# Windowed attention and MLP with a depthwise convolution: hidden tiles on four banks, third head's copy moved up in ScalarE's order

### What does this kernel compute?

```python
# x: (16, 112, 112, 96) float32; windows of 7x7, shift 3, 3 heads of 32
xn = layer_norm(x); wins = windows(roll(xn, (-3, -3)))          # 49 tokens each
q, k, v = heads(wins @ qkv_w + qkv_b)
attn = softmax(q * scale @ k.T + rel_bias + mask)
x = x + roll(unwindow((attn @ v) @ proj_w + proj_b), (3, 3))
y = layer_norm(x)
x = x + gelu(y @ fc1_w + fc1_b) @ fc2_w + fc2_b                 # hidden 384
# second layer: relu, 3x3 depthwise convolution, 1x1 convolution, affine of a batch norm
y = conv_depthwise(relu(x), dw_kernel) + dw_bias
out = batch_norm(y @ pw_kernel + pw_bias)
```

### Which lines change?

The six hidden tiles used banks 2, 4, 1, 2, 4, 1, and each of the last three waited for the gelu three tiles back. They now use 2, 4, 1, 0, 2, 4: the fourth waits for no gelu, the fifth for the first, the sixth for the second. The weighing's odd half, which wrote bank 0, writes bank 7. On ScalarE the copy of the third head's probabilities moves from behind the third gelu to ahead of the second.

```diff
+HIDDEN_BANKS = (2, 4, 1, 0, 2, 4)
+WEIGHED = (5, 7)
@@ TensorE: hidden(t, parts)
                     elif i == 2:
                         pe.wait_ge(xt_ready, nth(t + 2, 2, 1))
-                    elif i > 2:
-                        pe.wait_ge(h_ready, nth(t - 1, 6, i - 3))
+                    elif i > 3:
+                        pe.wait_ge(h_ready, nth(t - 1, 6, i - 4))
                     rows, tokens = slice(m * 128, (m + 1) * 128), slice(first * PT_, (first + n) * PT_)
-                    to = bank[(2, 4, 1)[m]][:, 0:n * PT_]
+                    to = bank[HIDDEN_BANKS[i]][:, 0:n * PT_]
@@ TensorE: weigh_one
-                return pe.matmul(bank[(5, 0)[odd]][h * HD:(h + 1) * HD, at:at + NT],
+                return pe.matmul(bank[WEIGHED[odd]][h * HD:(h + 1) * HD, at:at + NT],
@@ ScalarE: gelus
-                    act.activation(hT[:, m, first * PT_:(first + n) * PT_], bank[(2, 4, 1)[m]][:, 0:n * PT_],
+                    act.activation(hT[:, m, first * PT_:(first + n) * PT_], bank[HIDDEN_BANKS[i]][:, 0:n * PT_],
@@ ScalarE: attention_out
-                    src = bank[(5, 0)[odd]][0:C, 0:HALF].rearrange("p (w j r) -> p j w r", w=PAIRS, j=WS)
+                    src = bank[WEIGHED[odd]][0:C, 0:HALF].rearrange("p (w j r) -> p j w r", w=PAIRS, j=WS)
@@ ScalarE: the step
                     gelus(t + 1, range(0, 1))
                     probs_turned(t + 1, 0)
                     probs_turned(t + 1, 1)
+                    probs_turned(t + 1, 2)
                     gelus(t + 1, range(1, MC))
-                    probs_turned(t + 1, 2)
                     gelus(t + 1, range(MC, MC + 1))
                     gelus(t + 1, range(MC + 1, MC + 2))
                     attention_out(t + 1)
```

### What does the profiler show before the change?

How to read it: one execution, slowest core, us unless ns; L and a number is a source line. 1 busy time by engine, 2 the same in 40 slices (tenths; PEclk the granted TensorE clock), 3 DMA queues, 4 the chain that set the end, 5 groups by cost and what they waited for, 6 DMA issues and landing times.

```text
span 765.1 us, 29587 instructions; the slowest of 8 cores (763.2 to 765.1 us)
## 1 busy us (share of the span) xinstructions
PE 678.1 (89%) x10392; PEld 507.6 (66%) x10392; DVE 651.6 (85%) x1685; ACT 554.3 (72%) x1284; POOL 366.8 (48%) x332
## 2 busy tenths in 40 slices
PE   4779999999999989999999999999999999998794
PEld 2466667776766766676676667667766766676563
DVE  6667488898888889888889988888999999988986
ACT  1557878877777887777788777778877777787551
POOL 2744444554653455464445545544564554434410
PEclk9979999999999999999999999999999999999798
DMA  3101001011111101111110111111011111000001
GB/s 94 28 24 29 28 24 38 29 44 43 32 41 39 39 28 45 43 28 45 38 40 28 44 44 31 41 39 40 28 43 44 43 30 39 24 28 28 23 20 53
DMA packets 18346, 28.05 MB, mean 37 GB/s; under 512 B 5196, under 2 KB 11244, under 8 KB 18204
## 3 DMA queue, kind: packets, MB, share of 16 engines
q1 hardware_dynamic: 17916, 25.47, 11.7%
q10 hardware_dynamic: 288, 0.70, 0.3%
HBM read 10.52 MB, written 9.63 MB: 26 GB/s over the span
## 4 chain that ended last, share of the span: by engine, by line
PE 31%; ACT 26%; issue 18%; DVE 15%; POOL 7%; ACTq 1%; DMA 1%; DVEq 0%; SPq 0%; POOLq 0%
PE psum L498 8%; POOL rstd L1327 7%; PE psum L552 5%; DVE stats L1090 4%; PE psum L645 4%; ACT L852 4%; ACT probT L793 4%; ACT hT L784 4%; PE psum L490 3%; ACT x1n L763 2%; ACT qk L725 2%; ACT vw L742 2%; DVE x L1194 2%; DVE acc L1071 2%; PE psum L514 2%
## 5 line engine op out<-in xcount | busy, mean ns | idle before, releaser
L1071 DVE SCALAR_TENSOR_TENSOR acc<-ymap,channel_pack,acc 96x784 f32<-96x784 f32 (+3 forms) x331 | 276.7, 837 | 13.0 <-DVE acc L1071 0.5
L1327 POOL TENSOR_TENSOR rstd<-squares,minus_half 112x7 f32<-112x7 f32 x64 | 133.3, 2082 | 314.5 <-DVE squares L1114 314.5
L498 PE MATMUL psum<-hT,lane_pack 128*96 128x336 f32 (+1 forms) x384 | 141.9, 492 | 0.0
L490 PE MATMUL psum<-x1T_high,w_high 128*128 128x448 f32 (+1 forms) x192 | 77.0, 401 | 35.1 <-ACT hT L784 20.9
L784 ACT ACTIVATE hT<-psum,bfc 128x448 f32<-128x448 f32 (+1 forms) x192 | 104.2, 575 | 3.4 <-PE psum L492 3.2
L1318 POOL TENSOR_TENSOR prob<-prob,srec 128x392 f32<-128x392 f32 x96 | 81.6, 851 | 29.2 <-DVE srec L1044 25.4
L1308 POOL TENSOR_TENSOR prob<-prob,smax 128x392 f32<-128x392 f32 x96 | 84.5, 895 | 14.3 <-DVE smax L1028 11.6
L1194 DVE TENSOR_TENSOR x<-psum,x_in 112x384 f32<-112x384 f32 x64 | 32.4, 507 | 54.9 <-PE psum L645 53.9
L498 PEld LDWEIGHTS psum<-hT,lane_pack 128*96 128x96 f32 x384 | 56.0, 163 | 29.9 <-issue 14.6
L763 ACT ACTIVATE x1n<-x,rstd 112x96 f32<-112x96 f32 x128 | 37.5, 363 | 48.7 <-POOL rstd L1327 48.7
L490 PEld LDWEIGHTS psum<-x1T_high,w_high 128*128 128x128 f32 x192 | 36.4, 190 | 54.6 <-issue 51.1
(11 more groups left out here) (122 smaller groups left out, 1424.7 us busy)
## 6 DMA issues: line engine op xcount, KB each, us to landing
out<-o_tile SPq DMA_DIRECT2D x31, 294.0 KB, 2.8
x_in<-x SPq DMA_DIRECT2D x32, 275.6 KB
k<-qk SPq DMA_DIRECT2D x64, 49.0 KB, 1.9
ymap<-ymap SPq DMA_DIRECT2D x32, 85.5 KB, 2.1
x_in<-x SPq DMA_DIRECT2D x32, 10.5 KB
x_in<-x SPq DMA_DIRECT2D x32, 7.9 KB
channel_pack<-by_channel ACTq DMA_DIRECT2D x1, 440.5 KB, 3.1
lane_pack<-by_lane ACTq DMA_DIRECT2D x1, 245.5 KB, 4.7
```

The lines of the kernel that those rows point to most:

```text
L490: pe.matmul(to, w1_high[:, rows], x1T_high[:, tokens], start=True, stop=False)
L498: return pe.matmul(y_tiles[:, first:first + n], w2[:, m, :], hT[:, m, first * PT_:(first + n) * PT_].rearrange("p (j x) -> p j x", j=n), s ...
L1071: last = dve.scalar_tensor_tensor(out=dst, in0=src, scalar=taps[:, i:i + 1], in1=dst, op0=ALU.mult, op1=ALU.add)
L1327: pool.tensor_tensor(b["rstd"][:], b["squares"][:], minus_half[0:PT_], ALU.pow)\
```

### How fast was the old version?

| | |
|---|---|
| time, median of 3 | 768.14 us |
| the profiled execution | 766.94 us |
| its span on the profiled core | 765.1 us |
| spans of the eight cores | 763.2 to 765.1 us |
| PE, TensorE's matmuls, busy | 678.1 us (89%) |
| DVE, VectorE, busy | 651.6 us (85%) |
| ACT, ScalarE, busy | 554.3 us (72%) |
| POOL, GpSimd, busy | 366.8 us (48%) |
| chain that ended last, by engine | PE 31%, ACT 26%, issue 18%, DVE 15%, POOL 7% |
| first matmul of a hidden tile (L490), idle before it | 35.1 us, of which 20.9 us ended by a gelu (L784) |

### What was expected?

ScalarE's order ahead of the weighing was taken to pace each strip: 31 x 0.9 = 28 us gained, less 2 us for strips where VectorE becomes the bound, so 768 - 26 = 742 us, range 736 to 754.

### Did it help?

New time over old: 0.9625, so faster.

The changed kernel takes 739.5 us (median of 4 runs) against 767.81 us of the kernel before: ratio 0.9625, 95% interval 0.9611 to 0.9639, 28.3 us less. The profiled execution took 738.49 us, with spans of 732.4 to 736.6 us on the eight cores. The granted clock, 0.973 to 0.983 over the cores, is that of before (0.975 to 0.982).

The account below looks back on a forecast made before the run.

Parts of the forecast that it names:

- ScalarE's order sets the pace: In each of 32 strips, ScalarE's gelus and probability copies set when TensorE may weigh; third copy moves to about 413.2-413.7.
- both halves act together: With the third copy earlier, the fifth hidden tile needs only the first gelu, so TensorE runs tiles four and five back to back.
- The size of the step, 0.9 us: TensorE weighs at about 413.95 instead of 414.87: 0.67 us gelu stall plus 0.23 us copy wait, 0.9 us earlier.
- the copy of the attention's output would not come to hold up the projection: On ScalarE, now behind two gelus, it starts some 0.25 us before 416.05, ends near 416.7, ahead of the projection at 417.4.
- the step comes through: VectorE waits 1.8 us a strip for the projection, so the whole 0.9 us shortens the strip: 31 x 0.9 = 28 us.
- VectorE takes some of it back: VectorE keeps about 0.9 us of wait, almost none in short-wait strips (0.98 us); 2 us taken off where it becomes the bound.
- The way to the other side: Third head turned later in other strips, ScalarE stands on the moved copy: 771 us; slower by over 0.3% given 0.02.

### Why was the prediction right, and by which terms?

The main cause of the 28.3 us: ScalarE no longer puts two gelus between the second and the third copy of the turned probabilities, so TensorE weighs the values 1.03 us earlier in a strip (2.03 us after the first gelu instead of 3.06), and the new banks let the fifth hidden tile run during the copies, so that it doesn't take the copy's place as the thing waited for.

- That ScalarE's order sets the pace was right. With none, one and two gelus ahead of the third copy, on the new banks, the weighing starts 2.03, 2.54 and 3.06 us after the first gelu. The kernel takes 739.5 us with none and 753.1 us with one. With two it took 805.5 us, but its one core whose clock held had a span of 763.0 us, against 763.2 to 765.1 us of the kernel before.
- That both halves act together was in the forecast (the fifth tile "needs only the first gelu") and is shown. The new order on the old banks took 775.5 us, 0.9% slower, as the fifth tile then stood 1.10 us for the second gelu. Putting only the old wait back into the changed kernel took 775.0 us. The Trainium skill, PSUM — Partial Sum Buffer, section "PSUM bank collisions raise a hardware error", asks for semaphores between engines by bank; no run here shows what happens without them. In this kernel the fifth tile would also have overwritten what the second gelu reads, so on a shared bank the wait had to be there; that the waits, and not the data's place, are the cost is what these two runs show.
- The size of the step, 0.9 us, was made of the wrong parts. It added the 0.67 us stall on the gelu and the 0.23 us wait on the copy, as if TensorE's own work would bound the weighing. The forecast had TensorE free and weighing 2.14 us after the first gelu (413.95 - 411.81). It was free at 1.59 us (396.43 - 394.84) and still waited 0.45 us for the third copy. The forecast had left the fourth tile where it was; that tile no longer waits for the first gelu and starts 1.12 us after the first transpose of the probabilities (395.26 - 394.14) instead of 1.47 (412.56 - 411.09), and back to back the two tiles take 1.17 us instead of twice 0.70. The gain is the two gelus taken out of ScalarE's way, 1.03 us. The stall on the gelu was never worth its 20.9 us: with the new banks and the old order it only moved into the wait ahead of the weighing, which still started 3.06 us after the first gelu.
- That the copy of the attention's output would not come to hold up the projection was right: it starts 3.68 us after the first gelu (398.52 - 394.84) where the forecast had about 4.0 and the kernel before 4.24, and it ends 0.98 us ahead of the projection.
- That the step comes through was right: in the middle of the run VectorE waits 0.83 us for the projection on core 3 where it waited 1.86 us. The idea that VectorE takes some of it back was right too, though the forecast knew these strips only as those with a short wait. In the timeline of core 3 of the kernel before, the sum that follows the projection in two late strips:

```profile
596.82 1.05 DVE L1194 TENSOR_TENSOR x<-psum,x_in 112x384 f32<-112x384 f32 x2 [0.64 <-PE psum L645]
...
618.97 1.05 DVE L1194 TENSOR_TENSOR x<-psum,x_in 112x384 f32<-112x384 f32 x2 [0.62 <-PE psum L645]
```

and the same core of the kernel after:

```profile
570.48 0.91 DVE L1196 TENSOR_TENSOR x<-psum,x_in 112x384 f32<-112x384 f32 x2
...
591.80 0.91 DVE L1196 TENSOR_TENSOR x<-psum,x_in 112x384 f32<-112x384 f32 x2
```

In the middle of the run a strip fell from 22.15 to 21.12 us. In these late ones, where VectorE also does one tap of the last strip in each step, it had only 0.62 us to wait, has none left, and a strip takes 591.80 - 570.48 = 21.32 us after 22.15: 0.83 us gained instead of 1.03. Over all 32 strips the first and the last of these sums stand 685.9 us apart before (43.2 to 729.1) and 655.2 us after (43.7 to 698.9), 30.7 us less, or 0.99 us for each of 31 steps, so the strips of this core give back 31 x 1.03 - 30.7 = 1.2 us. The rest of the way to 28.3 us lies outside these strips: core 3's span fell by 30.1 us (765.1 to 735.0), but after the change the slowest is core 6, with 736.6 us. So the forecast of 742 us was 2.5 us too high: the step was 0.13 us larger (31 x 0.13 = 4 us), and against 31 x 1.03 us 3.6 us were missing in the end, where 2 us had been allowed, and of these 3.6 us the strips with VectorE as the bound account for no more than 1.2 us on core 3. That two of the terms were off in opposite directions brought the total closer than the step.
- The way to the other side, a third head turned too late so that ScalarE stands on the moved copy, did not occur: in the strip of the timeline TensorE had turned the third head by 395.49 us and ScalarE's three copies ran in one piece from 395.36 to 396.73 us, and over that core's whole trace ScalarE stood 2.7 us, in 4 places, for turned probabilities, as much as on the profiled core before the change.

### What carries over to other kernels?

When one engine's product is needed by another, count the work in the maker's own queue between the moment its input is ready and the operation; here that work, two gelus, was the gain, and not the stall that the consumer showed elsewhere. A consumer's stall that is taken away ahead of a second wait can simply move into that wait, so try the order and the buffers together: here either alone brought nothing or a loss. And look at TensorE's granted clock by core whenever a change joins two short stops of TensorE into a long one: the same idle time in one piece cost 37 us more here than in two.

### What did the runs show of the hardware?

With the new banks and ScalarE's old order TensorE stood about 1.5 us (1.25 to 1.60) in one piece in each strip of some 22 us, and was busy around it. Over 100 to 700 us the granted clock of seven cores was 0.93 to 0.98, and the kernel took 805.5 us. On core 6 the clock was still 1.00 in the microsecond after the stop and 0.58 on average in the next 4.1 us, and a strip took 23.8 us instead of 22.15. One core of the eight, with the same stops, held 1.00 in that stretch and ended 41.5 us before the slowest (763.0 against 804.5 us). Which cores ended that early (763.0 to 765.3 us) changed from execution to execution: core 5, core 4, core 3, then cores 1 and 7. So it isn't a matter of one particular core; what decides it stays open.

With the same order and banks and the stop split by a wait (listed as 0.67 and 0.23 us, the same 3.78 us from the first transpose to the weighing) the granted clock over 100 to 700 us was 1.00 on all eight cores of the profiled execution, and the kernel took 768.6 us. With one gelu between the second and the third copy, and so a stop of 0.96 us in each strip, it was 1.00 on all eight too. With the new order on the old banks the stop was 1.10 us, and on the slowest core three strips out of some thirty were longer, the first of them with the clock at 0.66 for 4.5 us. The Trainium skill, TensorE: Matmul & The Clock Gate, section "What's actually happening", says that "the default state is throttled, and activity releases the throttle"; a clock that falls after idleness on a loaded core agrees with it.
